# Middle pass of a four-layer image kernel: mask rows and third image turned by DMA instead of TensorE, convolution half a slot later

**Profile.** One profiled execution on the slowest core, in us unless ns is written; L12 is line 12 of the kernel. 1 busy time (PEld: TensorE's weight loads), 2 busy tenths in 40 slices (PEclk: granted clock), 3 DMA queues, 4 the chain that ended last, 5 costly groups with the idle time before them and its releaser, 6 DMA issues. The chain is left out here.

```text
span 6381.2 us, 86337 instructions
## 1 busy us (share of the span) xinstructions
PE 5740.4 (90%) x28328; PEld 3036.1 (48%) x28328; DVE 3528.0 (55%) x7485; ACT 2658.0 (42%) x4163; POOL 2030.0 (32%) x2127
## 2 busy tenths in 40 slices
PE   7999999999999999999959999999999999997000
PEld 4454444544454444544435555555555555554000
DVE  5333333333333333333338888888888888886333
ACT  3111111111111111111127777777777777774777
POOL 2343333333333333333323333333333333331000
PEclk9999999999999999999979999999999999998555
DMA  2444444443444434443432333333333333321999
GB/s 55 100 106 119 107 99 103 115 114 100 99 107 119 106 100 103 116 113 100 100 117 96 109 106 108 110 106 106 106 106 106 106 106 106 106 94 78 419 425 404
DMA packets 658451, 813.03 MB, mean 127 GB/s; under 512 B 575480, under 2 KB 575736, under 8 KB 576120
## 3 DMA queue, kind: packets, MB, share of 16 engines
q1 hardware_dynamic: 658176, 809.32, 40.7%
HBM read 338.38 MB, written 336.59 MB: 106 GB/s over the span
## 5 line engine op out<-in xcount | busy, mean ns | idle before, releaser
L557 PE MATMUL p_tt<-tt_hi,p_xT_hi 128*128 128x512 f16 x4096 | 1553.5, 379 | 25.6 <-DMA p_xT_lo<-p_x_lo 19.7
L557 PE MATMUL p_tt<-tt_lo,p_xT_hi 128*128 128x512 f16 x4096 | 1553.4, 379 | 0.0
L557 PE MATMUL p_tt<-tt_hi,p_xT_lo 128*128 128x512 f16 x4096 | 1553.3, 379 | 0.0
L646 DVE SCALAR_TENSOR_TENSOR p_x<-p_tt,p_x 128x512 f32<-128x512 f32 x256 | 177.1, 692 | 1477.5 <-PE p_tt L557 1477.5
L590 ACT ACTIVATE p_x_hi<-p_hat 128x512 f16<-128x512 f32 x256 | 161.6, 631 | 1939.3 <-DVE p_hat L664 1928.1
L890 PE MATMUL p_f<-p_mask,p_blur 128*128 128x512 f32 x2048 | 966.6, 594 | 1.0 <-ACT p_fsq L984 1.0
L896 PE MATMUL p_q<-p_sq,p_blur 128*128 128x512 f32 x2048 | 962.4, 592 | 1.1 <-ACT p_sq L1000 1.1
L852 POOL TENSOR_TENSOR p_mask<-p_mask,p_step 128x512 f32<-128x512 f32 x256 | 327.0, 1278 | 1351.3 <-DVE p_step L1116 1349.5
L557 PEld LDWEIGHTS p_tt<-tt_hi,p_xT_hi 128*128 128x128 f16 x4096 | 401.0, 98 | 508.4 <-DMA p_xT_lo<-p_x_lo 20.0
L557 PEld LDWEIGHTS p_tt<-tt_hi,p_xT_lo 128*128 128x128 f16 x4096 | 401.0, 98 | 483.6 <-issue 1.1
L557 PEld LDWEIGHTS p_tt<-tt_lo,p_xT_hi 128*128 128x128 f16 x4096 | 401.0, 98 | 475.5 <-issue 1.1
(11 more groups left out here) (119 smaller groups left out, 9019.8 us busy)
## 6 DMA issues: line engine op xcount, KB each, us to landing
x_rows<-p_x SPq DMA_DIRECT2D x128, 1024.0 KB, 6.3
y_rows<-p_y SPq DMA_DIRECT2D x128, 1024.0 KB, 4.0
p_y<-y_rows SPq DMA_DIRECT2D x128, 1024.0 KB, 7.2
p_x<-x_rows SPq DMA_DIRECT2D x128, 1024.0 KB, 7.5
p_x<-in_x_dram SPq DMA_DIRECT2D x64, 1024.0 KB, 8.5
out_dram<-p_relu SPq DMA_DIRECT2D x64, 1024.0 KB, 9.1
p_xT_hi<-p_x_hi SPq DMA_TRANSPOSE x256, 2.4
p_xT_lo<-p_x_lo SPq DMA_TRANSPOSE x256, 2.5
```

What stands on the lines that cost most here:

```text
L557: last = nc.tensor.matmul(tt_ps[n % 2][:], a[:, k, :], group(b[:, k, :], n), start=(k == 0 and i == 0), stop=(k == BLOCKS - 1 and i == 2))
L646: dve.scalar_tensor_tensor(group(x1[:], g).rearrange("p (n k) -> p n k", k=W), tt_ps[g % 2][:].rearrange("p (k n) -> p n k", k=W), 1.0 / T ...
```

**Starting point.**

| What | Value |
|---|---|
| time, median of 3 runs | 6383.02 us (6382.71 to 6385.72) |
| time of the profiled execution | 6383.04 us |
| span of the profiled execution | 6381.2 us |
| TensorE (PE) busy over the span | 5740.4 us, 90% |
| VectorE (DVE) busy | 3528.0 us, 55% |
| ScalarE (ACT) busy | 2658.0 us, 42% |
| GpSimd (POOL) busy | 2030.0 us, 32% |

**Computes.**

```python
x = x + _L0_conv_ref(_gn(x), core0, core1, core2, bias)          # tensor-train product
x = x + _L1_conv_ref(_gn(x), lin_w, lin_b, gamma, beta)          # 3x3 convolution, batch norm, relu
x = x + _L2_conv_ref(_gn(x))                                     # edge-preserving blur, threshold
x = x + _L3_conv_ref(_gn(x), lin_w, lin_b, gamma, beta)          # 3x3 convolution, batch norm, relu

def _L2_conv_ref(x):
...
    mask = jnp.clip(x, 0.0, 1.0)
    for _ in range(NUM_ITERS):                                   # NUM_ITERS = 2, blur: 7x7 Gauss
        filtered = blur(mask)
        local_mean_sq = blur(mask * mask)
        local_var = jnp.maximum(local_mean_sq - filtered * filtered, 0.0)
        edge_weight = jnp.exp(-local_var * 10.0)
        mask = edge_weight * filtered + (1.0 - edge_weight) * mask
    return (mask > THRESHOLD).astype(x.dtype)
```

**Change tried.** In the middle pass the thresholded mask is turned back to image rows by two DMA transposes into a new buffer `over_rows`, and VectorE adds from there instead of from PSUM. The third image is normalised into the layout of columns and channel rows, two of its four groups at a time with one blur square between the halves, split into float16 parts `x3_hi` and `x3_lo` as rows, and these two are turned by DMA transposes into `x3T_hi` and `x3T_lo`. The waits of the SyncE queue ahead of each pair of turns are set apart by small increments of a semaphore. The convolution's two halves move to later places in TensorE's slot, and the statistics and the store of its result to the slot behind, so the loop runs one slot longer at its end. The four PSUM banks keep the second image's transposes and the convolution. The exponential writes in place (`var`) and the buffer `weight` goes; relu, squares and copies have other places in ScalarE's order, VectorE's order changes likewise, and the normalisation of the second image is done a slot earlier, for tile t + 2.

```diff
--- before.py
+++ after.py
@@ -726,15 +726,16 @@
         relu = sb("p2_relu", [P, FEAT])
         xhat = sb("p2_xhat", [P, FEAT])
         x3 = sb("p2_x3", [P, FEAT])
-        x3hat = sb("p2_x3hat", [P, FEAT])
+        x3hat = sb("p2_x3hat", [P, W, CH])
         mask = sb("p2_mask", [P, 2, 2, C, P])
         sq = sb("p2_sq", [P, 2, 2, C, P])
         fsq = sb("p2_fsq", [P, 4, UNIT])
         var = sb("p2_var", [P, 4, UNIT])
-        weight = sb("p2_weight", [P, 4, UNIT])
 
         step = sb("p2_step", [P, 8, UNIT])
         over = sb("p2_over", [P, 2, C, P], F16)
+        over_rows = sb("p2_over_rows", [P, C, 2, P], F16)
+        x3_hi, x3_lo = sb("p2_x3_hi", [P, W, CH], F16), sb("p2_x3_lo", [P, W, CH], F16)
         x3T_hi, x3T_lo = sb("p2_x3T_hi", [P, W, P], F16), sb("p2_x3T_lo", [P, W, P], F16)
         y3 = sb("p2_y3", [P, W, CH])
         y_st = sb("p2_y_st", [P, C, STAT])
@@ -755,8 +756,6 @@
         f_ps, q_ps = banks("f"), banks("q")
 
         ps = banks("a") + banks("b")
-        ps = ps[2:] + ps[:2]
-        rows_ps = [bank[:].bitcast(F16) for bank in ps[2:]]
 
         x_in = [sem(f"p2_x_in{i}") for i in range(4)]
         y_in = pair("p2_y_in")
@@ -775,10 +774,11 @@
         weight_done, step_done = sem("p2_weight"), sem("p2_step")
         mask_done = sem("p2_mask")
         over_done = sem("p2_over")
-        tr_over = sem("p2_tr_over")
+        over_in, turn_clear = sem("p2_over_in"), sem("p2_turn_clear")
         x3_done = sem("p2_x3_done")
         x3hat_done = sem("p2_x3hat_done")
-        tr_x3, x3_hi_done, x3_lo_done = sem("p2_tr_x3"), sem("p2_x3_hi"), sem("p2_x3_lo")
+        x3_hi_done, x3_lo_done = sem("p2_x3_hi"), sem("p2_x3_lo")
+        x3T_in = sem("p2_x3T_in")
         conv_done, y3_done = sem("p2_conv"), sem("p2_y3_done")
         y3_stats = sem("p2_y3_stats")
         x3_stored, y3_stored, st_stored = sem("p2_x3_stored"), sem("p2_y3_stored"), sem("p2_st_stored")
@@ -796,6 +796,10 @@
         def flat(ap):
             return ap.rearrange("p c b -> p (c b)")
 
+        def part_of(rows, g):
+
+            return rows[:, :, CH // GROUPS * g:CH // GROUPS * g + CH // GROUPS]
+
         @block.sync
         def _(sp):
             sp.dma_start(ys[:, 0].rearrange("p w k -> p (w k)"), y1_d[0]).then_inc(y_in[0], 16)
@@ -804,22 +808,36 @@
             def slot(t):
                 f = t + 3
                 g = t + 4
+                if exists(t - 1, tiles):
+                    sp.wait_ge(over_done, t.times(2))
+                    sp.sem_inc(turn_clear, 1)
+                    need(sp, x3_done, t.times(2, -2))
+                    sp.sem_inc(turn_clear, 1)
+                    for o in range(2):
+                        sp.dma_start_transpose(out=over_rows[:, :, o, :], in_=flat(over[:, o])).then_inc(over_in, 16)
+                if exists(t - 3, tiles):
+                    sp.wait_ge(y3_done, t.times(4, -8))
+                    sp.dma_start(y3_d[t.times(1, -3)], y3[:].rearrange("p w k -> p (w k)")).then_inc(y3_stored, 16)
                 if exists(g, tiles):
                     need(sp, relu_done, t.times(1, 3))
                     sp.dma_start(ys[:, g.place(2)].rearrange("p w k -> p (w k)"), y1_d[g.times(1)]).then_inc(y_in[g.place(2)], 16)
+                if exists(t - 3, tiles):
+                    sp.wait_ge(y3_stats, t.times(1, -2))
+                    sp.dma_start(moments_of(stats_d)[t.times(1, -3)], y_mv[:].rearrange("p c s -> p (c s)")).then_inc(st_stored, 16)
                 if exists(t - 1, tiles):
                     sp.wait_ge(x3_done, t.times(2))
                 if exists(f, tiles):
                     sp.dma_start(xs[:, f.place(4)], x1_d[f.times(1)]).then_inc(x_in[f.place(4)], 16)
                 if exists(t - 1, tiles):
                     sp.dma_start(x3_d[t.times(1, -1)], x3[:]).then_inc(x3_stored, 16)
-                if exists(t - 2, tiles):
-                    sp.wait_ge(y3_done, t.times(4, -4))
-                    sp.dma_start(y3_d[t.times(1, -2)], y3[:].rearrange("p w k -> p (w k)")).then_inc(y3_stored, 16)
-                    sp.wait_ge(y3_stats, t.times(1, -1))
-                    sp.dma_start(moments_of(stats_d)[t.times(1, -2)], y_mv[:].rearrange("p c s -> p (c s)")).then_inc(st_stored, 16)
-
-            slots(sp, slot, -3, 3, tiles - 5, tiles + 1)
+                    sp.wait_ge(x3_lo_done, t.times(4))
+                    sp.sem_inc(turn_clear, 1)
+                    need(sp, conv_done, t.times(4, -4))
+                    sp.sem_inc(turn_clear, 1)
+                    for out, rows in ((x3T_hi, x3_hi), (x3T_lo, x3_lo)):
+                        sp.dma_start_transpose(out=out[:], in_=rows[:].rearrange("p w k -> p (w k)")).then_inc(x3T_in, 16)
+
+            slots(sp, slot, -3, 3, tiles - 5, tiles + 2)
             sp.wait_ge(x3_stored, 16 * tiles)
             sp.wait_ge(y3_stored, 16 * tiles)
             sp.wait_ge(st_stored, 16 * tiles)
@@ -899,15 +917,14 @@
 
             def conv(t, n):
 
-                if n >= 2 and exists(t + 1, tiles):
-                    pe.wait_ge(mask_in, t.times(4, n + 5))
-                elif n >= 2 and exists(t - 1, tiles):
-                    pe.wait_ge(x3_done, t.times(2, n - 3))
-
+                if exists(t + 3, tiles):
+                    pe.wait_ge(mask_in, t.times(4, n + 13))
+                elif exists(t - 1, tiles):
+                    pe.wait_ge(y3_done, t.times(4, n - 3))
+                if n == 0:
+                    pe.wait_ge(x3T_in, t.times(32, 32))
                 steps = list(conv_steps(n))
                 for i, (w_in, j0, j1) in enumerate(steps):
-                    if w_in % 4 == 0 or i == 0:
-                        pe.wait_ge(x3_lo_done, t.times(4, max(n, w_in // 4) - 7))
                     at = P * (w_in - 1 + j0 - 4 * n)
                     for v, (a, b) in enumerate(((x3T_hi, c_hi), (x3T_hi, c_lo), (x3T_lo, c_hi))):
                         last = nc.tensor.matmul(ps[n][:, at:at + P * (j1 - j0)], a[:, w_in, :], b[:, P * j0:P * j1],
@@ -916,59 +933,33 @@
                 last.then_inc(conv_done, 1)
 
             def slot(t):
-                cur, nxt, prv, old = (exists(t + k, tiles) for k in (0, 1, -1, -2))
+                cur, nxt, old = (exists(t + k, tiles) for k in (0, 1, -2))
                 if cur:
                     unit(t, 0, 0, 0)
                     unit(t, 0, 0, 1)
-                if old:
-                    conv(t, 0)
-                    conv(t, 1)
-                if prv:
-
-                    for j in range(2):
-                        if old:
-                            pe.wait_ge(x3_lo_done, t.times(4, j - 5))
-
-                        pe.wait_ge(over_done, t.times(2, j - 1))
-                        for k in range(8):
-                            last = nc.tensor.transpose(rows_ps[j][:, P * k:P * k + P], over[:, k % 2, CG * j + k // 2, :], ident16)
-                        last.then_inc(tr_over, 1)
+                if nxt:
+                    pe.wait_ge(xhat_done, t.times(1, 2))
+                    for j in range(4):
+                        if exists(t - 3, tiles):
+                            pe.wait_ge(y3_done, t.times(4, j - 11))
+                        else:
+                            need(pe, mask_in, t.times(4, j + 1))
+                        for k in range(CG):
+                            c = CG * (j // 2) + k
+                            last = nc.tensor.transpose(ps[j][:, P * k:P * k + P], xhat[:, HW * c + P * (j % 2):HW * c + P * (j % 2) + P], ident)
+                        last.then_inc(tr_mask, 1)
                 if cur:
                     unit(t, 0, 1, 0)
                     unit(t, 0, 1, 1)
-                if nxt:
-
-                    pe.wait_ge(xhat_done, t.times(1, 2))
-                    for j in range(4):
-                        if j >= 2 and prv:
-                            pe.wait_ge(x3_done, t.times(2, j - 3))
-                        elif old:
-                            pe.wait_ge(y3_done, t.times(4, j - 7))
-                        else:
-                            need(pe, mask_in, t.times(4, j + 1))
-                        cg, half = j // 2, j % 2
-                        for k in range(CG):
-                            c = CG * cg + k
-                            last = nc.tensor.transpose(ps[j][:, P * k:P * k + P], xhat[:, HW * c + P * half:HW * c + P * half + P], ident)
-                        last.then_inc(tr_mask, 1)
+                if old:
+                    conv(t - 2, 0)
+                    conv(t - 2, 1)
                 if cur:
                     unit(t, 1, 0, 0)
                     unit(t, 1, 0, 1)
                 if old:
-                    conv(t, 2)
-                    conv(t, 3)
-                if prv:
-
-                    pe.wait_ge(x3hat_done, t.times(1))
-                    for j in range(4):
-                        if old and (j >= 2 or not nxt):
-                            pe.wait_ge(y3_done, t.times(4, j - 7))
-                        elif nxt:
```

(233 more changed lines are left out.)

**Forecast.** The prediction took TensorE to bound the middle pass: 6,383 - 172 (transposes removed) + 12 (additional slot) + 16 (new waits) gives about 6,239 us, with 6,205 to 6,330 us for 8 times in 10.

**After the run.** The kernel now needs 3.4% more time.

The changed kernel takes 6598.19 us against 6383.48 us before (medians of four runs each): 214.7 us slower, a ratio of 1.0336 with a 95% interval of 1.0318 to 1.0354. The forecast was 6,239 us.

The account below looks back on a forecast made before the run.

Parts of the forecast that it names:

- TensorE set the pace before: Middle pass: TensorE busy for all 2,000 us of steady state, at a granted clock of 1.00.
- the transposes that took 2.69 us of its slot: TensorE's slot, middle pass: mask transposes of 0.89 us and third-image transposes of 1.80 us go to DMA.
- from TensorE's shorter work to a shorter slot: Middle pass: a slot can fall by 2.69 us, from 39.50 to 36.81 us, over 64 tiles 172 us.
- new waits of about 0.25 us: Middle pass: VectorE's waits for the turned mask partly come back to TensorE, 0.25 us a slot, 16 us in all.
- VectorE's work, 89% of the shorter slot: Middle pass: VectorE keeps nearly all its work, 32.8 us of a 36.81 us slot, in fixed order.
- the turned tiles land in time: Middle pass: four DMA transposes per slot; first-pass pair lands within 5.3 and 4.7 us, and the convolution leaves room.
- The price named for a slower kernel, 6,490 us: Middle pass: turned mask lands late for VectorE, TensorE stalls 4.2 us a slot; about 6,490 us; slower given 0.16.
- ScalarE keeps nearly all of its work: Middle pass: ScalarE, busy 1,426.80 of 2,000 us before, was to keep nearly all its work.
- The longer start and end: Middle pass: the additional slot at the end, with two DMA turns in its chain, costs some 12 us once.

**Why the prediction was wrong.**

The main cause of the 215 us: GpSimd works in a fixed order, with the root of the third image's variance ahead of the update of the mask's second channel group. The change did not touch that order, but it moved the third image's moments in VectorE's order from ahead of the weighted steps to behind them. In one slot of the changed kernel's trace, both steps for that update were done at 4,065.29 us and the update began at 4,069.84, after the root; ScalarE waited 5.37 us for it, VectorE then 3.00 us for ScalarE, TensorE 2.53 us for VectorE. With the updates put ahead of the root, and nothing else altered, the kernel took 6,423.3 us instead of 6,598.2: 175 of the 215 us.

Point by point:

- That TensorE set the pace before, busy for all of 2,000 us, was right, and the transposes that took 2.69 us of its slot are gone. Its busy time fell by less: with GpSimd's updates ahead of the root it is busy for 1,879.6 of 2,000 us, about 37.3 us of a slot and not 36.8. What makes the difference was not looked into.
- The step that failed is the next one: from TensorE's shorter work to a shorter slot, with new waits of about 0.25 us, a figure for which the prediction gave no row. The average slot did not fall by 2.69 us but rose from 39.28 to 42.47 us, so 3.19 + 2.69 = 5.9 us a slot came in place of the 0.25. TensorE was idle for about 4.3 of them (10% of a slot); in that same slot, two groups of blur products at a lower granted clock took 1.8 us more than usual. The prediction asked whether VectorE's work, 89% of the shorter slot, would fit. As the timeline reads, what bounds is no engine's sum of work but a round of waits: VectorE's moments, GpSimd's root and update, ScalarE's squares with the two halves of the third image's normalisation between them, VectorE's differences, and so to the next moments. No engine in that round is full (VectorE is busy 78% of the changed kernel's stretch). Two links of it were tested: GpSimd's order was worth 175 us, and keeping its updates apart from VectorE's steps another 58 us, as told below.
- That the turned tiles land in time held. The prediction took 5.3 and 4.7 us for turns of 2,048 columns; the third image's took 4.4 and 5.5 us (medians), the mask's, which have 1,024 columns each, 3.3 us, and no engine waited for them.
- The price named for a slower kernel, 6,490 us, had the direction but the wrong cause. It had the turned mask landing late. VectorE does not wait for that turn, and with both turns of the mask done twice the kernel took 6,602.1 us, against 6,598.2.
- That ScalarE keeps nearly all of its work was mis-sized: a group of the third image's normalisation, which now reads with a stride, takes 1,255 ns on average instead of 808, about 1.8 us more in a slot, and it lies in the round as the timeline reads. With the halves of that normalisation taken from between ScalarE's squares, and nothing else altered, the kernel took 6,594.4 us, only 4 us less, so their place is not the cause of the loss; what their greater length costs by itself was not tried.
- The longer start and end were put at 12 us; 7.5 + 8.9 = 16 us were measured.

Where the saving went once GpSimd's order is mended: that kernel's slot, 39.69 us, still stands at the old length. Leaving a third of the convolution's products out on top of it gave 6,419.1 us against 6,423.3, and 3 of these 4 us lie between the two chips. So TensorE no longer sets the pace, and what it saves becomes idle time. A part of the rest has a cause that was shown: GpSimd's first update of a pair started with VectorE's second weighted step, and the step took 1.80 us instead of 0.69. With each pair of updates begun only after both steps, the kernel took 6,364.8 us, 58 us less, and 0.3% less than the kernel before. The Trainium skill, page "SBUF — State Buffer", section "Who interferes with whom", says that a VectorE instruction with two inputs in SBUF contends with a GpSimd instruction that reads SBUF, and its section "SBUF: two separate sides" that the one that starts first keeps the shared ports for the whole instruction. The traces agree: the step, with two such inputs, began 0.02 us after the update and ended 0.55 us after the update did, while a difference with one input in PSUM took its usual 0.66 us beside a GpSimd addition.

The remaining 38.7 - 36.8 = 1.9 us a slot is not settled. In the trace of the kernel with the updates behind both steps VectorE still waits for ScalarE, in total 240 us of the 2,000 us stretch, about 4.7 us a slot; which of these waits lie on the round was only read, not tested.

**What to carry to other kernels.**

Before work is taken off the engine that sets the pace, follow the round of waits among the others at the shorter slot, through the order of engines that the change does not touch as well: a producer moved back in one queue makes every instruction behind its consumer in another queue late. When a list of waits shows that nobody waits for an engine any more, less work for it is worth little or nothing, here at most 4 us for a third of the convolution's products. And a reordering that mends a wait may put a GpSimd operation beside a VectorE one with both inputs in SBUF, so look for stretched instructions after it.

**What the runs showed of the hardware that was not expected.**

- A VectorE step of 0.69 us with both inputs in SBUF took 1.80 us beside a GpSimd update of 1.27 us, and up to 2.84 us beside an addition of 2.36 us; these two GpSimd operations kept their length. The other way round, the last small operation of the root (128 x 4), begun while such a step ran, took 0.35 us instead of 0.20.
- After TensorE's wait of 2.53 us in the changed kernel, the next two groups of four blur products took 2.33 and 2.87 us from start to start instead of 1.72. The granted clock was 0.98 from 4,075 to 4,076 us, 0.50 from 4,076 to 4,079, which is the lower of its two levels, 1.2 GHz, and 1.00 again from 4,080. No engine waited for TensorE there. With ScalarE's square of the mask put behind the first blur result's square the granted clock stayed at 1.00 from 4,060 to 4,080 us, and the kernel still took 6,567.8 us, so the lower clock can hold little of the loss.
- A ScalarE normalisation of 512 float32 elements that read with a stride of 16 elements and wrote in runs of 32 took 1,255 ns, against 808 ns with both in a row. A copy to float16 with runs of 32 on both sides took 640 ns, against about 600 ns for one in a row out of PSUM, which points to the reading; the two were not taken apart.
- Four more DMA transposes in each slot raised the DMA engines' share from 0.31 to 0.50, and in the changed kernel no engine waited for a DMA in the 2,000 us stretch.
